# Swin blocks: one pair of PSUM banks for scores and transposes, and a new order of a chunk's parts

**Trace summary.** The page is one execution under the profiler, slowest core; times in us unless marked ns, Lnnn a source line. Parts: engine busy times, 40 slices in busy tenths (PEclk is TensorE's granted clock), DMA queues, the critical chain, the costliest instruction groups (busy, mean ns, idle before and its releaser), DMA issues. The chain is left out here.

```text
span 6288.4 us, 106006 instructions
## 1 busy us (share of the span) xinstructions
PE 5703.6 (91%) x42656; PEld 2512.2 (40%) x42656; DVE 4560.6 (73%) x7037; ACT 3941.7 (63%) x4349; POOL 2135.9 (34%) x2004
## 2 busy tenths in 40 slices
PE   7999999999999969999999979999997888888566
PEld 2222222222222212222222236666664566666355
DVE  6666666666666549999999957777775777777477
ACT  4777777777777747777777744455453455555465
POOL 2566566656666621112112112222221222222000
PEclk9999999999999979999999989898987999999688
DMA  1110101101010021111111000000001011111243
GB/s 33 23 26 16 31 9 33 24 16 33 8 26 16 9 46 34 24 38 38 38 38 31 14 19 17 15 18 17 16 18 26 14 18 20 20 19 15 73 119 92
DMA packets 214410, 179.00 MB, mean 28 GB/s; under 512 B 175713, under 2 KB 178529, under 8 KB 204705
## 3 DMA queue, kind: packets, MB, share of 16 engines
q1 hardware_dynamic: 213920, 172.23, 12.4%
HBM read 112.78 MB, written 47.71 MB: 26 GB/s over the span
## 5 line engine op out<-in xcount | busy, mean ns | idle before, releaser
L214 POOL TENSOR_TENSOR a_sum_p<-a_sum_p,a_p 128x512 f32<-128x512 f32 x960 | 1233.3, 1285 | 731.4 <-ACT a_p L265 729.4
L265 ACT ACTIVATE a_p<-a_s_ps 128x1024 f32<-128x1024 f32 x1024 | 1044.1, 1020 | 434.5 <-PE a_s_ps L460 427.6
L714 DVE TENSOR_SCALAR_CACHE_REDUCE a_p<-a_s_ps 128x1024 f32<-128x1024 f32 x1024 | 1212.8, 1222 | 69.6 <-PE a_s_ps L778 39.6
L680 ACT ACTIVATE a_p<-a_p,a_nrow 128x4096 f32<-128x4096 f32 x256 | 949.8, 3711 | 412.7 <-DVE a_nrow L717 412.7
L473 PE MATMUL a_acc<-a_p,a_vt 128*64 128x512 f32 x4096 | 1104.2, 617 | 0.6 <-ACT a_accs L251 0.6
L790 PE MATMUL a_acc<-a_p,a_vs 128*64 128x512 f32 x4096 | 1001.0, 610 | 1.1 <-ACT a_res L687 0.5
L345 DVE TENSOR_SCALAR_CACHE_REDUCE a_srow<-a_s_ps 128x1024 f32<-128x1024 f32 x512 | 626.4, 1223 | 345.7 <-PE a_s_ps L448 345.7
L355 DVE TENSOR_REDUCE a_mparts<-a_s_ps 128x1 f32<-128x1024 f32 x512 | 626.2, 1223 | 239.0 <-PE a_s_ps L448 239.0
L969 POOL TENSOR_TENSOR w_rstd<-w_var,w_minus_half 128x8 f32<-128x8 f32 x160 | 275.8, 1724 | 1386.8 <-ACT w_var L1005 1386.8
L448 PE MATMUL a_s_ps<-a_ks,a_qs 96*128 96x512 f16 x2048 | 627.2, 388 | 17.6 <-DMA a_ks<-a_hb 12.9
L460 PE MATMUL a_s_ps<-a_qs,a_ks 97*128 97x512 f16 x2048 | 620.7, 385 | 2.6 <-DMA a_qs<-a_mrow 2.1
(11 more groups left out here) (170 smaller groups left out, 7732.3 us busy)
## 6 DMA issues: line engine op xcount, KB each, us to landing
bl_s<-bl_drow SPq DMA_DIRECT2D x8, 2048.0 KB, 7.4
a_xa<-x SPq DMA_DIRECT2D x8, 1024.0 KB, 7.6
a_xr<-x SPq DMA_DIRECT2D x16, 512.0 KB, 6.7
a_rden<-a_rrow SPq DMA_DIRECT2D x64, 128.0 KB, 2.9
after_attention<-a_res SPq DMA_DIRECT2D x64, 128.0 KB, 2.4
a_xa<-after_attention SPq DMA_DIRECT2D x8, 1024.0 KB, 7.6
a_xr<-after_attention SPq DMA_DIRECT2D x16, 512.0 KB, 8.5
a_qs<-a_packed SPq DMA_DIRECT2D x32, 256.0 KB, 4.6
```

The source lines that it names most:

```text
L214: e.tensor_tensor(sum_p[:, y], sum_p[:, y], p[:, kt % NP, CH:UQ], ALU.add).then_inc(addp_done, 1)
L265: e.activation(p[:, kt % NP], s_ps[:, slot_b(kt)].rearrange("p a n -> p (a n)"), ACT.Exp).then_inc(exp_done, 1)
L680: e.activation(p[:, s], p[:, s], ACT.Exp, bias=nrow[:, s:s + 1], accum_out=z[:, s:s + 1]).then_inc(exp_done, 1)
L714: e.tensor_scalar(p[:, s, c * PW:c * PW + PW], s_ps[:, c % 2].rearrange("p a n -> p (a n)"), 1.0, None, ALU.mult, ALU.max, accum_out=nm[:, ...
```

**Old kernel.**

| | first Swin stage, 4000 to 4400 us | second Swin stage, 5000 to 5400 us |
|---|---|---|
| PE (TensorE) busy | 91% | 88% |
| DVE (VectorE) busy | 71% | 76% |
| ACT (ScalarE) busy | 50% | 52% |
| POOL (GpSimd) busy | 27% | 25% |
| granted TensorE clock, share of 2.4 GHz | 0.90 | 0.95 |

**Reference program.**

```python
t = layernorm(x.reshape(B, C, H * W).transpose(0, 2, 1), pe_g, pe_b)
for i, shift in enumerate((0, 4)):
    h = layernorm(t, norm1_g[i], norm1_b[i])          # rolled by shift, cut in windows -> xw
    q, k, v = split(xw @ qw + qb); q = q * SCALE
    attn = einsum('bhnd,bhmd->bhnm', q, k) + bias[None]   # + mask where shift > 0
    attn = softmax(attn, axis=-1)
    o = einsum('bhnm,bhmd->bhnd', attn, v) @ pw + pb      # back from windows, rolled back
    t = t + o
    h2 = layernorm(t, norm2_g[i], norm2_b[i])
    t = t + (gelu(h2 @ f1w + f1b) @ f2w + f2b)
```

**Change tried.** Scores and transposes share one pair of banks, sp: scores of a quad wait until the copy of the quad two before is done, and the transposes wait until the bias addition has read the scores of the next quad. The pair set free, lin_f, serves both MLP layers. The first norm's mean, centring and squares go to the last quarter of the iteration before (chunk b), GELU goes ahead of the copy, the first MLP layer goes from u = 3 to u = 2, the final residual goes behind the subtraction, and the other parts of the chunk are put in a new order on all engines. The value projection is read in two halves.

```diff
         xo = sb("xo", [128, 2, CH])
         lin_a = ps("lin_a", [128, 2, CH])
         lin_c = ps("lin_c", [128, CH])
-        s_ps = ps("s_ps", [128, 2, CH])
-        pt_ps = ps("pt_ps", [128, 2, CH])
+        lin_f = ps("lin_f", [128, 2, CH])
+        sp = ps("sp", [128, 2, CH])
...
-            for it in range(-1, NCHUNK + 2):
+            for it in range(-2, NCHUNK + 2):
                 for u in range(NQ):
-                    yield it, u, chunk(it + 1), chunk(it - 1), chunk(it - 2)
+                    yield it, u, chunk(it + 1), chunk(it + 2), chunk(it - 1), chunk(it - 2)
...
-            for it, u, a, c, f in steps():
+            for it, u, a, b, c, f in steps():
                 n = it * NQ + u
-                if u == 2 and c is not None:
-                    power(1, c)
                 if quad(n + 2):
                     keys(n + 2)
                 if u == 0 and a is not None and LA == 2:
                     power(0, a * LA)
                 if u == 1 and a is not None:
                     power(0, a * LA + LA - 1)
+                if u == 1 and c is not None:
+                    power(1, c)
...
-            for it, u, a, c, f in steps():
+                    e.activation(g[:, h], lin_f[:, h], ACT.Gelu, bias=col("fc1_b")).then_inc(g_done, 1)
+
+            for it, u, a, b, c, f in steps():
                 n = it * NQ + u
                 has_a, has_c = a is not None, c is not None
                 if u == 0 and has_a and LA == 2:
-                    squares(0, a * LA)
                     variance(0, a * LA)
                 if u == 1 and has_a:
                     squares(0, a * LA + LA - 1)
                 if u == 1 and has_c:
                     squares(1, c)
-                if u == 1 and has_a:
-                    variance(0, a * LA + LA - 1)
                 if u == 2 and has_a:
                     scaled(0, a * LA + LA - 1, "norm1", a)
                 if u == 2 and has_c:
-                    variance(1, c)
+                    scaled(1, c, "norm2", c)
+                if u == 3 and has_c:
+                    gelu(c)
                 if quad(n):
                     transposed(n)
                 if u == 0 and has_c:
                     turned(c)
                 if u == 0 and has_a and LA == 2:
                     scaled(0, a * LA, "pe", a)
-                if u == 2 and has_c:
-                    scaled(1, c, "norm2", c)
+                if u == 1 and has_a:
+                    variance(0, a * LA + LA - 1)
+                if u == 1 and has_c:
+                    variance(1, c)
+                if u == 3 and b is not None and LA == 2:
+                    squares(0, b * LA)
                 if quad(n + 1):
                     exponentials(n + 1)
-                if u == 3 and has_c:
-                    gelu(c)
...
-                e.scalar_tensor_tensor(xo[:, f % 2], lin_c[:], col("fc2_b"), x2[:], ALU.add, ALU.add).then_inc(xo_done, 1)
+                e.scalar_tensor_tensor(xo[:, f % 2], lin_f[:, 0], col("fc2_b"), x2[:], ALU.add, ALU.add).then_inc(xo_done, 1)
...
+                if c:
+                    e.wait_ge(xo_done, c)
...
+            for it, u, a, b, c, f in steps():
                 n = it * NQ + u
                 has_a, has_c = a is not None, c is not None
-                if u == 0 and has_a and LA == 2:
-                    e.wait_ge(x_loaded[a % NC], (a // NC + 1) * 16 * XD)
-                    centre(0, a * LA, x[:, a % NC])
                 if quad(n + 1):
                     add_bias(n + 1)
+                if u == 0 and quad(n - 1):
+                    outputs(n - 1)
                 if u == 1 and has_c:
                     residual(c)
+                if u == 3 and has_a:
+                    values(a, 1)
+                if quad(n + 1):
+                    maxima(n + 1)
+                if u in (1, 3) and quad(n - 1):
+                    outputs(n - 1)
                 if u == 1 and has_a:
-                    e.wait_ge(x_loaded[a % NC], (a // NC + 1) * 16 * XD)
+                    if LA == 1:
+                        e.wait_ge(x_loaded[a % NC], (a // NC + 1) * 16 * XD)
                     centre(0, a * LA + LA - 1, t[:, a % NC])
+                if u == 1 and has_c:
+                    centre(1, c, x2[:])
                 if u == 2 and has_a:
                     normal(0, a * LA + LA - 1)
-                if u == 3 and has_a:
-                    values(a)
-                if u == 0 and quad(n - 1):
+                if u == 2 and has_c:
+                    normal(1, c)
+                if u == 2 and quad(n - 1):
                     outputs(n - 1)
-                if quad(n + 1):
-                    maxima(n + 1)
-                if u == 0 and f is not None:
-                    finished(f)
-                if u and quad(n - 1):
-                    outputs(n - 1)
-                if u == 1 and has_c:
-                    centre(1, c, x2[:])
+                if u == 2 and has_a:
+                    key_query(a)
                 if quad(n + 1):
                     subtract(n + 1)
                 if u == 0 and has_a and LA == 2:
                     normal(0, a * LA)
-                if u == 2 and has_a:
-                    key_query(a)
-                if u == 2 and has_c:
-                    normal(1, c)
+                if u == 0 and f is not None:
+                    finished(f)
+                if u == 3 and b is not None and LA == 2:
+                    e.wait_ge(x_loaded[b % NC], (b // NC + 1) * 16 * XD)
+                    centre(0, b * LA, x[:, b % NC])
+                if u == 3 and has_a:
+                    values(a, 0)
...
                 e.wait_ge(kb_done, n + 1)
-                if n:
-                    e.wait_ge(soft_done, (n - 1) * 3 + 1)
+                if n == 1:
+                    e.wait_ge(soft_done, 1)
+                if n >= 2:
+                    e.wait_ge(pt_done, n - 1)
...
             def transposes(n):
                 e.wait_ge(e_done, n + 1)
-                if n:
-                    e.wait_ge(pt_done, n)
+                e.wait_ge(soft_done, min(n + 1, NQUAD - 1) * 3 + 1)
                 for a in range(8):
...
+                    ins = e.transpose(sp[:, a // 4, a % 4 * 128:a % 4 * 128 + 128], p[:, n % 2, a * 128:a * 128 + 128],
...
-                    e.wait_ge(v_done, a * 4)
+                    e.wait_ge(v_done, a * 4 - (2 if LA == 2 else 0))
...
             def query_key(a):
-                e.wait_ge(norms_done[0], 3 * LA * (a + 1))
-                if a >= 3:
-                    e.wait_ge(g_done, a * 2 - 4)
+                e.wait_ge(norms_done[0], 3 * LA * a + 3 * LA)
+                if a:
+                    e.wait_ge(v_done, a * 4)
...
-                for h in range(2):
+                for h in (1, 0):
...
             def turn_o(c):
                 e.wait_ge(out_done, c * 8 + 8)
-                if c:
-                    e.wait_ge(xo_done, c)
...
             def hidden(c):
                 e.wait_ge(norms_done[1], c * 3 + 3)
-                e.wait_ge(v_done, min(c * 4 + 12, NCHUNK * 4))
+                if c:
+                    e.wait_ge(xo_done, c)
                 for h in range(2):
                     r = slice(64 * h, 64 * h + 64)
-                    e.matmul(lin_a[:, 1] if h else lin_c[:], w1[r], h2[r], start=True, stop=True).then_inc(fc1_ps, 1)
+                    e.matmul(lin_f[:, h], w1[r], h2[r], start=True, stop=True).then_inc(fc1_ps, 1)
...
                 e.wait_ge(g_done, f * 2 + 2)
                 for h in range(2):
-                    ins = e.matmul(lin_c[64 * h:64 * h + 64], w2[:], g[:, h], start=True, stop=True)
+                    ins = e.matmul(lin_f[64 * h:64 * h + 64, 0], w2[:], g[:, h], start=True, stop=True)
...
-            for it, u, a, c, f in steps():
+            for it, u, a, b, c, f in steps():
                 n = it * NQ + u
                 has_a, has_c = a is not None, c is not None
-                if u == 0 and has_a and LA == 2:
-                    first_mean(a)
                 if quad(n + 1):
                     scores(n + 1)
                 if u == 1 and has_c:
                     projection(c)
-                if u == 1 and has_a:
-                    if LA == 2:
-                        second_mean(a)
-                    else:
-                        first_mean(a)
-                if u == 2 and has_a:
-                    spread(0, a * LA + LA - 1)
                 if u == 3 and has_a:
                     values(a)
                 if quad(n - 1):
                     products(n - 1)
                 if u == 0 and has_a and LA == 2:
                     square_sums(0, a * LA)
+                if u == 1 and has_a:
+                    if LA == 2:
+                        second_mean(a)
+                    else:
+                        first_mean(a)
                 if u == 1 and has_c:
                     third_mean(c)
+                if u == 2 and has_a:
+                    spread(0, a * LA + LA - 1)
```

(47 more changed lines are left out.)

**Estimate beforehand.** The prediction took queue order to set the time, with an almost always busy TensorE as the floor after the change. Savings of (3.8 + 2.7) x 32 = 208 us, cut to 160, gave 6135 us, range 6050 to 6260.

**Effect.** The edit hardly moved the run time (-0.2%).

The changed kernel takes 6281.92 us (median of 20 runs, 6264.35 to 6299.48) where the kernel before took 6295.18 (20 runs, 6285.56 to 6305.03): a ratio of 0.998, 95% interval 0.9972 to 0.9988. It is faster by 0.2%, about a sixteenth of the unreduced sum in the prediction (13 us of 208).

The account below looks back on a forecast made before the run.

Parts of the forecast that it names:

- unreduced sum: Both Swin stages: 3.8 us plus 2.7 us saved a chunk, times 32, makes 208 us.
- TensorE's hole: First stage, u=0: TensorE stands 2.13 us for the squares, slow matmuls behind; the change should remove it.
- VectorE's wait of 4.09 us before the final residual: First stage, u=0: VectorE stands 4.09 us mid-softmax, blamed on TensorE standing 2.13 us for the squares.
- The sum by quarters: New queues laid end to end with trace durations: first stage's chunk 30.3 us for 34.1, second's 27.6 for 30.3.
- TensorE is then almost always busy, which is the floor: Both stages after the change: TensorE's work bounds the chunks, at 30.3 and 27.6 us.
- The strongest counter-case: In u=1 and u=2, late copy and norm chain open a TensorE hole: 5 us a chunk, near 6340 us; slower 0.08.
- the shared banks bind only in u = 1: Scores-to-copy ring, some 4.7 us a quad, under the shortest quarter's 6.9, binds only where the copy is late, u=1.
- The reduction by a quarter: Whole kernel: three quarters of 208 us counted, as hand-overs never all close; 160 us, hence 6135 us.

**Why the prediction was wrong.**

The main cause: the new order closes TensorE's hole in the first stage as forecast, but TensorE then runs at half clock for longer than before, and this costs nearly all of the gain. In a chunk of the first stage the kernel before had one stretch of half clock of about 6.8 us; the changed one has two, of 3.4 and 6.8 us. Streaming 128 columns in place of 2 in the sums of squares ("wide sums" from here on), with order and waits untouched, takes the changed kernel from 6281.92 to 6089.14 us and the granted clock of the first stage from 0.86 to 1.00; the same edit in the old order gives 6287.7 us for 6294.5.

- That the old order's hole closes was right: the 2.13 us in which TensorE stood before the squares of u = 0 are gone in the first stage. VectorE's wait of 4.09 us before the final residual did not go with it but mostly moved to the normalization just ahead, where VectorE stands 3.51 us, and 1.93 with the wide sums.
- The sum by quarters was close, for a clock that never falls. For the first stage it had u = 1, 2, 3, 0 at 8.3, 8.3, 6.5 and 7.2 us, 30.3 together; with the wide sums the trace has 7.93, 8.23, 6.42 and 7.30, 29.88. For the second stage it had 27.6, and with the wide sum in u = 0 of the first stage alone, which leaves the second stage as it is in the changed kernel, chunks of it ran in 27.39 us where the granted clock stayed at 1.00.
- The step that failed is "TensorE is then almost always busy, which is the floor". TensorE was recorded as 96% busy, but the durations behind the sum were those of full clock, and the prediction took slow matmuls for a consequence of long holes alone; half clock without a hole stood in the sum at nothing. In the first stage of the changed kernel the longest idle time ahead of the slow matmuls was 0.53 us in u = 0 and 0.40 us in u = 1. What ran ahead were the sums of squares, 2 columns to a matmul; in u = 1 the change put two of them in a row. The result was 8.87 us in u = 0, where the sum had 7.2, and 10.99 in u = 2, where it had 8.3.
- Narrow sums do not bring half clock every time: the six chunks of 27.39 us had two of them in a row. What else it takes, no run here isolates.
- The strongest counter-case, a chain of variance, power and spread that opens a new hole in TensorE, with slow matmuls behind it, at 5 us a chunk, came in its effect and not by its cause. Slow matmuls do follow u = 1, and the chunk read takes 34.12 us where the wide sums give 29.88, 4.2 us more; but no hole of the kind opened, and with that chain unchanged the wide sums take the 4.2 us away. The kernel ended at 6282 and not near 6340 us.
- That the shared banks bind only in u = 1, where the copy stands behind both squares, was wrong. There the copy ended at 4423.43 us and the scores began at 4423.85, right behind the sums of squares. They bind at the start of u = 0, where the scores wait for the copy: TensorE stands 0.34 us in the first stage and 1.2 us in the second, in every chunk, also with the wide sums. All the half clock that the wide sums leave in the steady chunks follows those 1.2 us; the second stage's chunk is 28.15 us on average, where those that it does not touch take about 27.5.
- With the wide sums the kernel came within 2 us of the unreduced sum, 6295 - 208 = 6087. That is partly luck: the first stage saved 4.3 us a chunk for a forecast 3.8, the second 2.1 for 2.7. The reduction by a quarter, for hand-overs that do not close, was not needed.

The Trainium skill, in TensorE: Matmul & The Clock Gate, section "Part 1: The HAM clock gate", says that a hardware block sets TensorE's clock from how busy it has been recently, with 1.2 and 2.4 GHz as its levels. The trace agrees with the levels: windows of 1 us read 0.50 or 1.00, or between where the clock changed. The same page, under "A second HAM failure mode: psum-queue depth-cycling", tells of a kernel in which TensorE stands idle for a moment between groups of matmuls so often that the clock goes up and down and throughput is lost. In the first stage such moments were 0.34 to 0.53 us; they stay with the wide sums (0.34 to 0.42 us), and the clock stays up all the same. In the second stage, where one of them is 1.2 us, some half clock stays too.

**What to carry to other kernels.**

A reorder that fills TensorE is not safely priced by full-clock durations: here the recorded busy time of the first stage rose from 91% to 96%, and its chunk went only from 34.21 to 33.77 us. Where the same matmul has two durations in a trace, here 1.04 and 1.86 us for 8 transposes, the granted clock in windows of 1 us shows where the slow stretch starts, and so which matmuls to try the next edit on. The sums of squares could take more columns for nearly nothing, as their weight loads alone took 0.97 us: 8 records took 1.03 to 1.05 us with 2 columns and 1.06 to 1.16 with 128, and the kernel gained 193 us.

**What was not expected of the hardware.**

In the first stage of the changed kernel the clock went to 0.50 twice a chunk, with TensorE standing idle for no more than 0.40 us ahead of one stretch and 0.53 us ahead of the other. With the wide sum in u = 0 of the first stage alone, the same instructions of the second stage took 27.39 us in one chunk and 32.32 in another of the same execution; the first had no half clock, the second 13.7 us of it. And one part of a chunk changes the clock behind another: in that same run the stretch behind u = 1, whose sums were left narrow, lasted 0, 3.4 or 6.8 us from chunk to chunk, where in the changed kernel it lasted 6.8 us in all but three of 28 chunks.
